# Typed relation products on row halves, attention expansion as float32r halves, and 32-bit work tables in a four-layer graph network

### Which function is being tuned?

```python
h = jnp.maximum(_layernorm(x), 0.0)
# layer 0: three node types, six relations, four heads of 64
k, q, v = (typed_linear(h, W, b).reshape(n, 4, 64) for W, b in ...)   # weights and bias by node type
k_rel = jnp.einsum('nhd,rhde->rnhe', k, rel_att)
v_rel = jnp.einsum('nhd,rhde->rnhe', v, rel_msg)
att = (q[dst] * k_rel[edge_type, src]).sum(-1) * rel_pri[edge_type] / jnp.sqrt(64.0)
# softmax of att over the edges of one (destination, relation), weighted sum of v_rel, mean over relations, ...
...
# layer 3, gat_conv, called twice: eight heads of 32
h = (x @ W).reshape(N, 8, 32)
alpha_s = jnp.einsum('nhc,hc->nh', h, a_src)
alpha_d = jnp.einsum('nhc,hc->nh', h, a_dst)
e = alpha_s[src] + alpha_d[dst]
e = jnp.where(e > 0, e, 0.2 * e)
ex = jnp.exp(e - segment_max(e, dst)[dst])
out = segment_sum(h[src] * (ex / (segment_sum(ex, dst)[dst] + 1e-16))[:, :, None], dst) + b
```

### What does the change do?

The work tables hold 32-bit integers in place of 16-bit ones, and the first two numbers of a row are masked with 0xFFFF behind each load. In the typed tables, the relation matrices are kept as 64 x 64 heads instead of block-diagonal 128 x 128 pairs, and each product uses one half of the rows with its own bank of the output. The normalised block is turned once, and VectorE multiplies it by the three type masks, which are loaded as broadcast rows; before, ScalarE made three masked copies, and each was turned. The bias product takes float32r operands, with the rounded bias and its remainder as two sets of rows. In the attention passes, the destination's alphas are split into a rounded part and a remainder, side by side in 16 columns, and the expansion is a float32r product; VectorE adds the two parts.

```diff
-    work = sb(top, "work", [1, NS + 2 * U + 2, 4], U16)
+    work = sb(top, "work", [1, NS + 2 * U + 2, 4], I32)
...
-    typed_work = sb(early, "typed_work", [1, NS + 2 * U + 2, 4], U16)
+    typed_work = sb(early, "typed_work", [1, NS + 2 * U + 2, 4], I32)
...
+                    "weights_ready", "hot", "stored", "link_dve", "zeroed", "b_ready"), ("w_in", "types_in", "b_in", "rel_in", "k_out")) as st:
             S = st.sem
             w3 = st.sb("w3", [P, 2, TYPES, 3 * D])
-            b3 = st.sb("b3", [TYPES, 3 * D])
-            rel = st.sb("rel", [P, 2, 2, RELS, P])
+            LOW = 32
+            BIAS = LOW + TYPES
+            b3 = st.sb("b3", [BIAS, 3 * D], F32R)
+            b_in = st.sb("b_in", [BIAS, 3 * D])
+            DK = D // H0
+            rel = st.sb("rel", [P, 2, 2, RELS, DK])
             pri = st.sb("pri", [P, 2, RELS])
-            rs3 = st.sb("rs3", [P, TYPES, NB])
-            nm3 = st.sb("nm3", [P, TYPES, NB])
-            hm = st.sb("hm", [P, TYPES, D])
...
+            h = st.sb("h", [P, D])
+            hot3 = st.sb("hot3", [BIAS, P], F32R)
+            mask_rows = st.sb("mask_rows", [P, TYPES, NPAD])
...
-            type_rows = st.sb("type_rows", [TYPES, NPAD])
-            psT = st.ps("psT", [P, 1024])
+            type_rows = st.sb("type_rows", [BIAS, NPAD])
+            psT = st.ps("psT", [P, 2 * P])
...
-            N_W = 9 * 2 + 3
+            N_W = 9 * 2
...
+            def head_rows(n, c):
+                return rows[:, :, n * D + c * P:n * D + (c + 1) * P].rearrange("p r (y d) -> p y r d", y=2)
+
+            def head_sums_of(c):
+                return psR[c][:, :].rearrange("p (y x) -> p y x", y=2)[:, :, 0:RELS * DK].rearrange("p y (r d) -> p y r d", r=RELS)
...
                 @block.gpsimd
                 def _(pool):
-                    nc.gpsimd.memset(rel[:, :, :, :, :], 0.0).then_inc(S["zeroed"], 1)
+                    nc.gpsimd.memset(b_in[:, :], 0.0)
+                    nc.gpsimd.memset(type_rows[:, :], 0.0).then_inc(S["zeroed"], 1)
...
-                    sp.dma_start(type_rows[:, :], type_rows_table).then_inc(S["types_in"], 16)
+                    for t in range(TYPES):
+                        sp.dma_start(mask_rows[:, t, :], type_rows_table[t, :].partition_broadcast(P)).then_inc(S["types_in"], 16)
...
-                    for n, w in enumerate(("bq", "bk", "bv")):
-                        sp.dma_start(b3[:, n * D:(n + 1) * D], a[w]).then_inc(S["w_in"], 16)
                     sp.wait_ge(S["zeroed"], START + 1)
+                    for lo in (0, LOW):
+                        sp.dma_start(type_rows[lo:lo + TYPES, :], type_rows_table).then_inc(S["b_in"], 16)
+                        for n, w in enumerate(("bq", "bk", "bv")):
+                            sp.dma_start(b_in[lo:lo + TYPES, n * D:(n + 1) * D], a[w]).then_inc(S["b_in"], 16)
                     for h in range(H0):
                         half = slice((h % 2) * 64, (h % 2) * 64 + 64)
                         for n, w in enumerate(("rel_att", "rel_msg")):
-                            sp.dma_start(rel[half, n, h // 2, :, half],
+                            sp.dma_start(rel[half, n, h // 2, :, :],
                                          a[w][:, h, :, :].rearrange("r d e -> d r e")).then_inc(S["rel_in"], 16)
...
-                    act.wait_ge(S["masks"], START + 1)
-                    def masked(b):
-
-                        for t in range(TYPES):
-                            last = nc.scalar.activation(hm[:, t, :], X[:, block_of(b), :].squeeze(1), ACT.Relu,
-                                                        bias=nm3[:, t, ds(b, 1)], scale=rs3[:, t, ds(b, 1)])
-                        last.then_inc(S["hm"], 1)
+                    def normalised(b):
+                        act.wait_ge(S["hT_ps"], START + b)
+                        normed(act, h[:, :], b).then_inc(S["hm"], 1)
...
-                    def masked_transposed(b):
-                        act.wait_ge(S["hT_ps"], START + b + 1)
-                        nc.scalar.copy(hT[:, :, :].rearrange("p a c -> p (a c)"), psT[:, 0:6 * P]).then_inc(S["hT"], 1)
-
...
                         if ahead:
-                            masked(b + 1)
+                            normalised(b + 1)
...
-                        if ahead:
-                            masked_transposed(b + 1)
...
                             act.wait_ge(S["rel"], START + 4 * b + 2 * n + 1)
-                            nc.scalar.copy(rows[:, :, n * D:n * D + P], psR[0][:, 0:RELS * P].rearrange(
-                                "p (r d) -> p r d", r=RELS)).then_inc(S["rel_a"], 1)
-
-                    masked(0)
-                    act.wait_ge(S["types_in"], 16)
+                            nc.scalar.copy(head_rows(n, 0), head_sums_of(0)).then_inc(S["rel_a"], 1)
...
+                    normalised(0)
+                    act.wait_ge(S["b_in"], 16 * 8)
                     types(0)
-                    masked_transposed(0)
...
-                    for t in range(TYPES):
-                        link(v.tensor_tensor(rs3[:, t, :], rstd[:, :], type_mask[:, t, :], ALU.mult))
-                        last = v.tensor_tensor(nm3[:, t, :], nmr[:, :], type_mask[:, t, :], ALU.mult)
-                        if t < TYPES - 1:
-                            link(last)
-                    last.then_inc(S["masks"], 1)
+
+                    def mask_turned(b):
+                        dve.wait_ge(S["hT_ps"], START + b + 1)
+                        wide = [P, TYPES, 2, P]
+                        v.tensor_tensor(hT[:, :, :].rearrange("p (t c) n -> p t c n", t=TYPES),
+                                        psT[:, :].rearrange("p (c n) -> p c n", c=2).unsqueeze(1).to_broadcast(wide),
+                                        mask_rows[:, :, ds(b * P, P)].unsqueeze(2).to_broadcast(wide), ALU.mult).then_inc(S["hT"], 1)
+
...
+                    dve.wait_ge(S["b_in"], 16 * 8)
+                    link(v.tensor_copy(b3[:, :], b_in[:, :]))
+                    v.tensor_tensor(b3[LOW:BIAS, :], b_in[LOW:BIAS, :], b3[LOW:BIAS, :].bitcast(F32), ALU.subtract).then_inc(S["b_ready"], 1)
+                    dve.wait_ge(S["types_in"], 16 * TYPES)
+                    mask_turned(0)
                     dve.wait_ge(S["rel_in"], 16 * 3 * H0)
                     link(v.tensor_scalar(pri[:, :, :], pri[:, :, :], 0.125, None, ALU.mult))
                     for c in range(2):
                         last = v.tensor_tensor(rel[:, 0, c, :, :], rel[:, 0, c, :, :],
-                                               pri[:, c, :].unsqueeze(2).to_broadcast([P, RELS, P]), ALU.mult)
+                                               pri[:, c, :].unsqueeze(2).to_broadcast([P, RELS, DK]), ALU.mult)
                         last.then_inc(S["weights_ready"], 1)
...
-                    with dve.Fori(0, NB) as b:
+                    def finish_block(b, ahead):
                         dve.wait_ge(S["qkv"], START + b + 1)
                         v.tensor_copy(kv[:, :], psY[:, D:3 * D]).then_inc(S["kv"], 1)
                         v.tensor_copy(NODE[:, block_of(b), 0:D].squeeze(1), psY[:, 0:D]).then_inc(S["kv"], 1)
+                        if ahead:
+                            mask_turned(b + 1)
                         dve.wait_ge(S["stored"], START + b)
                         for n in range(2):
                             dve.wait_ge(S["rel"], START + 4 * b + 2 * n + 2)
-                            v.tensor_copy(rows[:, :, n * D + P:(n + 1) * D], psR[1][:, 0:RELS * P].rearrange(
-                                "p (r d) -> p r d", r=RELS)).then_inc(S["rel_v"], 1)
+                            v.tensor_copy(head_rows(n, 1), head_sums_of(1)).then_inc(S["rel_v"], 1)
+
+                    if NB > 1:
+                        with dve.Fori(0, NB - 1) as b:
+                            finish_block(b, True)
+                    finish_block(NB - 1, False)
...
                 def _(pe):
-                    pe.wait_ge(S["w_in"], 16 * N_W)
-                    pe.wait_ge(S["weights_ready"], START + 2)
                     def transposed(b):
                         pe.wait_ge(S["hm"], START + b + 1)
-                        for q in range(2 * TYPES):
-                            last = nc.tensor.transpose(psT[:, q * P:(q + 1) * P], hm[:, q // 2, (q % 2) * P:(q % 2 + 1) * P], ident[:, :])
+                        pe.wait_ge(S["hT"], START + b)
+                        for c in range(2):
+                            last = nc.tensor.transpose(psT[:, c * P:(c + 1) * P], h[:, c * P:(c + 1) * P], ident[:, :])
                         last.then_inc(S["hT_ps"], 1)
 
...
                         for n in range(2):
                             for c in range(2):
                                 pe.wait_ge(S["rel_v" if c else "rel_a"], START + 2 * b + n)
-                                for lo, hi in ((0, 4), (4, RELS)):
-                                    last = nc.tensor.matmul(psR[c][:, lo * P:hi * P], kvT[:, 2 * n + c, :],
```

(67 more changed lines are left out.)

### Where does the old version spend its time?

One profiled execution on the slowest core, in us unless ns is written; L12 is line 12 of the kernel. 1 busy time (PEld: TensorE's weight loads), 2 busy tenths in 40 slices (PEclk: granted clock), 3 DMA queues, 4 the chain that ended last, 5 costly groups with the idle time before them and its releaser, 6 DMA issues. The chain is left out here.

```text
span 8855.8 us, 117974 instructions
## 1 busy us (share of the span) xinstructions
PE 6621.4 (75%) x27378; PEld 5056.8 (57%) x27379; DVE 5037.0 (57%) x9440; ACT 2600.3 (29%) x5775; POOL 4096.1 (46%) x4373
## 2 busy tenths in 40 slices
PE   4977777774556666689999999956878884778886
PEld 2546666663244444366666666635667663667665
DVE  3128888883333332266666666655566665566666
ACT  1225545541200000233333333333333332233332
POOL 0026666650067775044444344414566661666663
PEclk9988888887677777699999999976777776677776
DMA  3247777772033333143333343313444441444443
GB/s 92 94 148 228 232 226 229 226 214 62 0 107 105 105 105 82 45 122 113 112 116 115 109 117 114 117 49 118 130 127 131 134 132 50 137 125 134 133 131 86
DMA packets 439989, 1095.86 MB, mean 124 GB/s; under 512 B 102452, under 2 KB 177296, under 8 KB 439410
## 3 DMA queue, kind: packets, MB, share of 16 engines
q0 software_dynamic: 249344, 763.23, 30.8%
q1 hardware_dynamic: 190180, 328.60, 11.2%
HBM read 1009.55 MB, written 81.94 MB: 123 GB/s over the span
## 5 line engine op out<-in xcount | busy, mean ns | idle before, releaser
L741 POOL DMA_INDIRECT st_rows<-g_table,st_stage_idx x1632 | 1555.5, 953 | 937.6 <-DVE st_msg L2244 468.7
L835 POOL DMA_INDIRECT st_rows<-kv_table,st_stage_idx x832 | 831.2, 999 | 523.1 <-PE st_psM L1178 244.3
L2396 PE MATMUL st_psM<-st_msg,st_hot 128*128 128x273 f32 x3264 | 958.8, 455 | 105.1 <-DVE st_msg L2244 105.1
L687 POOL DMA_INDIRECT st_rows<-p_table,st_stage_idx x816 | 852.9, 1045 | 302.9 <-issue 220.3
L741 POOL DMA_INDIRECT st_rows<-h_table,st_stage_idx x816 | 775.8, 951 | 244.4 <-issue 236.9
L2396 PEld LDWEIGHTS st_psM<-st_msg,st_hot 128*128 128x128 f32 x3264 | 714.2, 224 | 302.9 <-DVE st_msg L2244 96.4
L1530 DVE TENSOR_TENSOR st_pre<-st_psP,st_rows 128x512 f32<-128x512 f32 x816 | 523.8, 683 | 593.3 <-PE st_psP L1621 380.9
L1627 PE MATMUL st_psC<-st_w,st_rT 128*128 128x256 f32 x3264 | 814.6, 392 | 0.0
L1627 PEld LDWEIGHTS st_psC<-st_w,st_rT 128*128 128x128 f32 x3264 | 587.2, 190 | 373.7 <-ACT st_rT L1588 213.1
L1437 PE MATMUL st_psM<-st_rows,st_hot 128*128 128x256 f32 x1632 | 502.7, 477 | 383.9 <-DMA st_rows<-h_table,st_stage_idx 193.3
L1583 ACT ACTIVATE st_gate<-st_pre 128x256 f32<-128x256 f32 x816 | 340.2, 417 | 1335.4 <-DVE st_pre L1530 1335.4
(11 more groups left out here) (395 smaller groups left out, 11900.0 us busy)
## 6 DMA issues: line engine op xcount, KB each, us to landing
st_dst_row<-in_dst_row SPq DMA_DIRECT2D x310, 512.0 KB, 5.4
kv_table<-st_rows_out SPq DMA_DIRECT2D x25, 1560.0 KB, 5.7
st_ea<-in_ea SPq DMA_DIRECT2D x103, 256.0 KB, 3.9
st_rows<-g_table,st_stage_idx POOLq DMA_INDIRECT x1632, 2.8
st_pens<-pen_table SPq DMA_DIRECT2D x208, 72.0 KB
st_rows<-kv_table,st_stage_idx POOLq DMA_INDIRECT x832, 5.0
st_rows<-h_table,st_stage_idx POOLq DMA_INDIRECT x816, 2.8
st_rows<-p_table,st_stage_idx POOLq DMA_INDIRECT x816, 3.8
```

Source lines behind the costliest of these rows:

```text
L687: pool.indirect_dma_start(out=rows[:, u * SLOTS + j, :], out_offset=None, in_=table, in_offset=bass.IndirectOffsetOnAxis(ap=stage_idx[:, u ...
L741: pool.indirect_dma_start(out=rows[:, slot, j, :], out_offset=None, in_=table, in_offset=bass.IndirectOffsetOnAxis(ap=stage_idx[:, g, u * ...
L835: pool.indirect_dma_start(out=rows[:, slot, j, :], out_offset=None, in_=kv_table, in_offset=bass.IndirectOffsetOnAxis(ap=stage_idx[:, g, u ...
L2396: last = nc.tensor.matmul(out[:, 0:MSG_W], onehots[:, j, :], msg[:, n, j, :], start=(j == 0), stop=(j == SLOTS - 1))
```

### What were the times without the change?

| what | before |
|---|---|
| median of three runs | 8863.77 us (8858.56 to 8864.38) |
| the profiled execution's own time | 8857.72 us |
| its span | 8855.8 us |
| mean granted TensorE clock | 0.816 |
| busy TensorE, weight loads | 6621.4 us (75%), 5056.8 us (57%) |
| busy VectorE, ScalarE, GpSimd | 5037.0 us (57%), 2600.3 us (29%), 4096.1 us (46%) |
| typed tables, first product to last | 134.5 to 577.7 us |
| attention passes, first expansion to last | 6058.3 to 8765.2 us |

### Faster or slower?

The edit saved 2.6% of the run time.

The changed kernel takes 8632.42 us (median of four runs, 8623.56 to 8636.78), against 8861.17 us before on the same chip. The ratio is 0.9744, interval 0.9727 to 0.9761: 229 us less. The profiled execution has a span of 8621.7 us.

What follows compares the result with a forecast made beforehand. TensorE was taken to bound the typed tables, a TensorE-VectorE ring the attention passes. 8864 - 75 (typed tables) - 205 (attention) + 30 (register work) = 8614 us; predicted 8610 us, range 8440 to 8740.

Steps and rivals of the forecast that it cites:

- three terms: Whole kernel: typed tables 75 us less, attention 205 us less, register instructions for masked counts 30 us more.
- the work tables: Masked counts add register instructions on every supertile, 510 over the passes, at about 0.05 us each: 30 us allowed.
- the attention's expansion: Two attention passes: one float32r pass replaces two records, halving expansion or better; 3.0 us in each of 68 groups, 205 us less.
- The typed tables: 25 blocks of about 17.7 us, bound by TensorE: 95 us off the path, 20 us for mask loads, net 75 us less.
- the ring: Attention passes: TensorE and VectorE, neither fully busy, were said to bound the 68 groups, 36.8 us each.
- VectorE's waits for TensorE: Attention, per group: 2.6 us for expansion, 2.7 us for sums; 3.4 us counted as recovered, less 0.4 us for second addition.
- The row halves: Typed tables' relation products: two halves running at once take about 3 us from each block's 7 us.
- Bias and transposes: Typed tables: one float32r bias pass and four of six transposes gone, about 1.3 us less; 0.5 us returns as kv-copy wait.
- The 4.9 MB of masks: Typed tables: masks loaded ahead of the weights cost 20 us at 230 GB/s.

### Why the sum was right and two of its three terms were wrong

The kernel became 229 us faster, and 250 us had been forecast (8614 against 8864 us; 8610 us as the predicted time). The total came close by luck, because two errors of about 200 us cancelled: the work tables, put at +30 us, gave -173 us, and the attention's expansion, put at -205 us, gave nothing behind them. The typed tables were put at -75 us and gave -59 us.

**Main cause: the register loads.** The prediction priced only the added mask and put the work tables at +30 us. With the 32-bit tables alone the kernel took 8684 instead of 8857 us, 173 us less, which is three quarters of the outcome. A queue that reads a row of the 16-bit table stands 987 ns on TensorE and 948 ns on VectorE; from the 32-bit table it is 332 and 344 ns, and the mask adds about 40 ns, close to the 50 ns that had been allowed. The edge MLP has one such load for a supertile on TensorE's and one on VectorE's queue, the typed pass and the attention up to three on a queue, in the order of the work. Where TensorE or VectorE is part of the ring that sets the pace, some of the saved time comes back: 38 us in the typed pass (102 supertiles, 0.37 us each), 49 us in the edge MLP (102, 0.48 us each), 93 us in the attention (204, 0.45 us each). In the edge MLP it shows as a shorter wait: TensorE stood 114 us for VectorE ahead of its products before, and 61 us with the tables alone. In the attention TensorE's granted clock rose as well, from 0.72 to 0.74; what share of the 93 us that is was not separated. In the weighted pass, where the gathers followed each other without other waits, the same loads saved nothing. The tables and the shorter expansion partly save the same time: behind the expansion the tables take only 29 us from the attention. The step that failed was to price only the instructions that the diff adds, and not the one whose operand type it changes. That load's 987 ns stood in the trace of before, under its source line; what a 32-bit load takes, no row of it showed.

**Attention expansion: the mechanism was right, the recovered time was not.** It had been forecast that one float32r pass would take away half or more of the expansion's time and that 3 us in each of 68 groups would come back, 205 us. The expansion did fall to less than half, from 168.5 to 78.4 us in 19 groups. Alone on the kernel before it gave 57 us of attention time, and behind the 32-bit tables nothing (2785.4 to 2791.6 us). The step that failed was to take VectorE's waits for TensorE (49.1 us for the expansion and 51.8 us for the sums in 19 groups) as time that is free to come back. These waits did shrink, to 4.1 and 37.1 us in the changed kernel, but 29.2 us of waiting for gathered rows took their place. The wait for TensorE had ended last, but the rows were not far behind it: 24 gathers in a group, at 0.95 us and 0.31 us between two, take 30 us of the group's 36.8 us, and a gather starts only when VectorE has released its rows. With the tables alone, and then in the changed kernel, the view of the gathered table gives what GpSimd waited for (first line, us and times) and how long VectorE's score addition waited for rows (second line):

```profile
  DVE st_msg L2251: 373.0, 98
...
  DVE st_et L2182: 125.3, 12
```

```profile
  DVE st_msg L2276: 391.4, 91
...
  DVE st_et L2206: 215.5, 28
```

VectorE's waits for rows rose from 125 to 216 us. The test of it: with half of the gathers left out in both kernels, the shorter expansion was worth 107 us (2751.4 against 2644.6 us). The other half of the forecast 205 us did not come even then; what else limits the ring was not taken apart.

**Typed tables: right in kind, with two terms too large.** 75 us less had been forecast, and 59 us came.
- The row halves do run at once: the records of a pair start 7 to 22 ns apart, and in most blocks the first and the last of the 16 records start 3.05 us apart where it was 5.07 us. In the others, 6 of 25 before and 11 now, the granted clock was at its lower level (1.2 GHz) meanwhile, and it takes over 4 us where it was 6.8. "TensorE: Matmul & The Clock Gate" of the Trainium skill, Part 3, has matmuls on different row groups run concurrently, about 4 ns apart at the start; the trace agrees, with a larger spacing. Forecast were 3 us a block; with the halves alone it was 1.8 us. The forecast added the cover of the 512-wide and the 256-wide records, 7 us a block, although the two overlap: from the first start to the last end it was 5.45 us in most blocks. And it left out the wait for the copies out of the outputs, 1.6 us a block (40.8 us in the stage, against 4.0 us before): two copies of 0.80 and 0.96 us were mostly hidden behind the longer products, and now they are not. The Trainium skill says this in "TensorEngine Tiling (Array Packing)", PSUM Bottleneck: tiling speeds up TensorE but not the copies out of PSUM, the memory of its outputs. The trace agrees with these 40.8 us in 25 blocks.
- Bias and transposes were put at 0.8 us a block net, 20 us; what the changed stage has beyond the halves is 16 us (369.7 against 385.9 us from first to last store).
- The 4.9 MB of masks were charged with 20 us ahead of the first block. VectorE had the last of the relation's small loads, the priorities, at 138.5 us instead of 129.9 us, and the first store of rows came at 159.1 us instead of 157.5 us, since the first block itself was shorter. About 9 us of the 20 were real, and most of that came back at once.

### What carries over to other kernels?

Look at the queues' own instructions too, not only at the engines' busy time: a register load repeated in every turn of a ring holds its queue for its whole time there, 0.89 to 0.99 us here, and its operand type is worth a look. Before counting a wait as recoverable, look for what would have ended it next; here the rows arrived close behind the product. And when products are made concurrent, compare the time of the copies that empty their outputs with the new time of the products.

### What did the hardware show that was not expected?

A TENSOR_LOAD of four 16-bit numbers into registers took 886 ns on ScalarE's queue, 948 ns on VectorE's and 987 ns on TensorE's, and of four 32-bit numbers 309, 344 and 332 ns: about three times as long for half of the bytes. Why was not tried. "DMA: Bandwidth & Descriptors" of the Trainium skill, Latency and other measured facts, gives a tensor_load a floor of about 600 ns. If that is the same instruction, the 32-bit loads from SBUF here are below it, and the measurement decides.
